# A graph network on one core: batch norm 1 with half products, pairwise sums in layer 2, and gathers moved between stages

### Which function is being tuned?

```python
def sage_conv(x, src, dst, Wl, Wr, b):
    n = x.shape[0]
    agg = jax.ops.segment_sum(x[src], dst, num_segments=n)
    deg = jax.ops.segment_sum(jnp.ones((src.shape[0],), x.dtype), dst, num_segments=n)
    agg = agg / jnp.clip(deg, 1.0)[:, None]
    return agg @ Wl.T + x @ Wr.T + b
...
    h = sage_conv(x, src, dst, Wl0, Wr0, b0)
    h = jax.nn.relu(batchnorm(h, g0, be0))
    res = h
    h = sage_conv(h, src, dst, Wl1, Wr1, b1)
    h = jax.nn.relu(batchnorm(h, g1, be1)) + res
    return sage_conv(h, src, dst, Wl2, Wr2, b2)
...
    x = _layernorm(x + _L0_gnn_ref(x, edge_index, ...), axis=-1)
    x = _layernorm(x + _L1_gnn_ref(x, edge_index, edge_type_32, 100000, ...), axis=-1)
```

### What does the change do?

Batch norm 1: the product of the transposed rows with `W0` (the node half above, the aggregate half below) and that with `W0_top` become two products of 64 rows each into two banks; VectorE copies one and adds the other, and ScalarE takes its ReLUs from the sum and from the upper half's bank. PE transposes two groups ahead, and multiplies by the halves one group ahead; SP loads ahead of the store of h0. The gathers of the relation weights move to layer 1, and `A_pre` holds three of every four groups instead of every second (`RING` is 4), so that layer 2 gathers the fourth. In layer 2 `PairSums` replaces `GroupSums`: products within pairs of tiles, a carry from pair to pair, and the kept rows of all tiles in SBUF; x1 is added by adding the identity to the own weights once. The diff, cut (a line of "..." marks what is left out; declarations of buffers and semaphores are among it):

```diff
+class PairSums:
...
+    def __init__(self, makers, dst_rows, dst_col, prev_last, width, sums=None):
+        sb, psum, sem, ring = makers
...
+        self.dst_tile = sb("run_dst_tile", [P, 2, GROUP], I32)
+        self.R = sb("run_R", [P, 2, 2, 3, P])
+        self.Q = sb("run_Q", [P, 2, 2, 2 * P])
+        self.kept = sb("run_kept", [P, 2, J, width])
+        self.sums = sums if sums is not None else psum("run_sums", 2)
...
+    def start_vector(self, eng):
+        eng.memset(self.kept[:, 1, J - 1, :], 0.0).then_inc(self.copied, 1)
+        eng.sem_inc(self.read, 2)
+    def select(self, eng, g, slot, turn):
+        eng.wait_ge(self.loaded[slot], 16 * turn + 16)
+        for i in range(2):
+            first, second = self.dst_tile[:, slot, 2 * i * P:(2 * i + 2) * P], self.dst_tile[:, slot, (2 * i + 1) * P:(2 * i + 2) * P]
+            t = g * J + 2 * i
+            eng.tensor_scalar(self.R[:, slot, i, 0:2, :].rearrange("p k c -> p (k c)"), first, cols(self.dst_col, t, 1), None,
+                              ALU.is_equal).then_inc(self.selected, 1)
+            eng.tensor_scalar(self.R[:, slot, i, 2, :], second, cols(self.dst_col, t + 1, 1), None,
+                              ALU.is_equal).then_inc(self.selected, 1)
+            eng.tensor_scalar(self.Q[:, slot, i, :], first, cols(self.prev_last, t, 1), None,
+                              ALU.is_equal).then_inc(self.selected, 1)
+    def place(self, i, k):
+        return self.sums[:, i, k * self.width:(k + 1) * self.width]
+    def add(self, eng, g, slot, i, message):
+        pair = 2 * g + i
+        eng.wait_ge(self.selected, 6 * g + 3 * i + 3)
+        if pair >= 2:
+            eng.wait_ge(self.copied, pair)
+        eng.matmul(self.place(i, 0), self.R[:, slot, i, 0, :], message(2 * i), start=True, stop=False)
+        eng.matmul(self.place(i, 1), self.R[:, slot, i, 1, :], message(2 * i), start=False, stop=False)
+        eng.matmul(self.place(i, 1), self.R[:, slot, i, 2, :], message(2 * i + 1), start=False, stop=False)
+    def carry(self, eng, g, slot, i):
+        eng.wait_ge(self.copied, 2 * g + i + 1)
+        last = self.kept[:, slot, 1, :] if i else self.kept[:, 1 - slot, J - 1, :]
+        for k in range(2):
+            ins = eng.matmul(self.place(i, k), self.Q[:, slot, i, k * P:(k + 1) * P], last, start=False, stop=k == 1)
+        ins.then_inc(self.summed, 1)
+    def keep(self, eng, g, slot, i):
+        eng.wait_ge(self.summed, 2 * g + i + 1)
+        if i == 0:
+            eng.wait_ge(self.read, g + 1)
+        eng.tensor_copy(self.kept[:, slot, 2 * i:2 * i + 2, :],
+                        self.sums[:, i, 0:2 * self.width].rearrange("p (k f) -> p k f", k=2)).then_inc(self.copied, 1)
+    def means(self, eng, g, slot, to, weight_col):
+        eng.wait_ge(self.copied, 2 * g + 3)
+        eng.tensor_tensor(to, self.kept[:, slot], cols(weight_col, g * J, J).unsqueeze(2).to_broadcast([P, J, self.width]),
+                          ALU.mult).then_inc(self.read, 1)
...
+        W_TILES = R_TILES // 2
+        rel_W = keep("rel_W", [P, W_TILES, OUT])
+        weight_rows = rel_weights.rearrange("r i o -> (r i) o")
         with ExitStack() as ctx:
...
-                loop_from(eng, 2, E_GROUPS, 2, gather)
+                for h in range(2, E_GROUPS):
+                    gather(h, h % 2, h // 2)
+                    for n in range((h - 2) * W_TILES // (E_GROUPS - 2), (h - 1) * W_TILES // (E_GROUPS - 2)):
+                        weights(n)
+                eng.wait_ge(w_got, 16 * W_TILES)
             @block.tensor
             def _(eng):
...
-        PRE = range(0, E_GROUPS, 2)
+        PRE = [g for g in range(E_GROUPS) if g % RING < 3]
         early = ExitStack()
...
-        weight_rows = rel_weights.rearrange("r i o -> (r i) o")
         A_pre = early.enter_context(nc.sbuf_tensor("A_pre", [P, len(PRE) * J, HID], F32))
...
                 def group(g, slot, turn):
-                    if not isinstance(g, int) or g + 1 < E_GROUPS:
-                        store_h0(g + 1, (slot + 1) % 2)
                     if not isinstance(g, int) or g + 3 < E_GROUPS:
                         eng.wait_ge(s_A, g + 2)
                         load(g + 3, (slot + 1) % 2)
+                    if not isinstance(g, int) or g + 1 < E_GROUPS:
+                        store_h0(g + 1, (slot + 1) % 2)
                     eng.wait_ge(s_copy, g + 1)
                     eng.dma_start(at(h1_dst, g), h1[:, slot, :]).then_inc(h1_stored[slot], 16)
...
             @block.gpsimd
             def _(eng):
-                for n in range(R_TILES // 2):
-                    eng.indirect_dma_start(rel_W[:, n, :], None, weight_rows,
-                                           bass.IndirectOffsetOnAxis(ap=weight_row[:, n:n + 1], axis=0))\
-                        .then_inc(w_got, 16)
                 for k, g in enumerate(PRE):
                     for j in range(J):
                         t = g * J + j
                         eng.indirect_dma_start(A_pre[:, k * J + j, :], None, agg1,
                                                bass.IndirectOffsetOnAxis(ap=slot_idx[:, t:t + 1], axis=0))\
                             .then_inc(a_got, 16)
-                eng.wait_ge(w_got, 16 * (R_TILES // 2))
                 eng.wait_ge(a_got, 16 * len(PRE) * J)
             @block.tensor
...
                     ins.then_inc(s_A, 1)
-                def first(g):
+                def first(g, slot):
                     eng.wait_ge(c_z, g + 2)
-                    eng.wait_ge(c_h0, g + 1)
-                    eng.matmul(pH0[:], W0[:], zT[:], start=True, stop=True).then_inc(s_H0, 1)
                     eng.wait_ge(c_v0, g + 1)
-                    eng.matmul(pV0[:], W0_top[:], zT[:], start=True, stop=True).then_inc(s_V0, 1)
+                    eng.wait_ge(c_z0, g + 1)
+                    eng.matmul(pV0[:], W0[0:IN], zT[0:IN, slot, :], start=True, stop=True)
+                    eng.matmul(pG0[:], W0[IN:], zT[IN:, slot, :], start=True, stop=True).then_inc(s_halves, 1)
                 def second(g, slot):
                     eng.wait_ge(c_h0, g + 2)
...
                     eng.matmul(pV1[:], Wr1T[:], h0v[:, slot, :], start=True, stop=True).then_inc(s_V1, 1)
                 def group(g, slot, turn):
-                    more = not isinstance(g, int) or g + 1 < E_GROUPS
-                    if more:
-                        turn_rows(g + 1, *later(slot, turn, 1, 2))
+                    if not isinstance(g, int) or g + 2 < E_GROUPS:
+                        turn_rows(g + 2, *later(slot, turn, 2, 2))
+                    if not isinstance(g, int) or g + 1 < E_GROUPS:
+                        first(g + 1, (slot + 1) % 2)
                     second(g, slot)
-                    if more:
-                        first(g + 1)
                 turn_rows(0, 0, 0)
-                first(0)
-                loop(eng, LAST, 2, group)
-                group(LAST, LAST % 2, LAST // 2)
+                turn_rows(1, 1, 0)
+                first(0, 0)
+                loop(eng, E_GROUPS - 2, 2, group)
+                for g in range(E_GROUPS - 2, E_GROUPS):
+                    group(g, g % 2, g // 2)
             @block.scalar
             def _(eng):
...
                     eng.sem_inc(h0_stored[slot], 16)
-                def group(g, slot, turn):
+                def copy_z(g, slot):
                     eng.wait_ge(s_Z, g + 1)
-                    eng.activation(zT[:], pZ[:], ACT.Copy).then_inc(c_z, 1)
+                    eng.activation(zT[:, slot, :], pZ[:], ACT.Copy).then_inc(c_z, 1)
+                def copy_a(g, slot):
                     eng.wait_ge(s_A, g + 1)
                     eng.activation(aT[:, slot, :], pA[:], ACT.Copy).then_inc(c_a, 1)
-                    eng.wait_ge(s_H0, g + 1)
+                def relus(g, slot, turn):
+                    eng.wait_ge(c_z0, g + 2)
                     eng.wait_ge(h0_stored[slot], 16 * turn + 16)
-                    eng.activation(h0[:, slot, :], pH0[:], ACT.Relu, bias=SH0D, scale=SC0).then_inc(c_h0, 1)
-                    eng.wait_ge(s_V0, g + 1)
+                    eng.activation(h0[:, slot, :], z0[:, slot, :], ACT.Relu, bias=SH0D, scale=SC0).then_inc(c_h0, 1)
                     eng.activation(h0v[:, slot, :], pV0[:], ACT.Relu, bias=SH0D, scale=SC0).then_inc(c_v0, 1)
-                loop(eng, E_GROUPS, 2, group)
+                def group(g, slot, turn):
+                    if not isinstance(g, int) or g + 2 < E_GROUPS:
+                        copy_z(g + 2, slot)
+                    if not isinstance(g, int) or g + 1 < E_GROUPS:
+                        relus(g + 1, *later(slot, turn, 1, 2))
+                    if not isinstance(g, int) or g + 2 < E_GROUPS:
+                        eng.wait_ge(s_H1, g + 1)
+                        copy_a(g + 2, slot)
+                for g in range(2):
+                    copy_z(g, g)
+                    copy_a(g, g)
+                relus(0, 0, 0)
+                loop(eng, E_GROUPS - 2, 2, group)
```

(124 more changed lines are left out.)

### What did one profiled run look like?

How to read it: one execution, slowest core, us unless ns; L and a number is a source line. 1 busy time by engine, 2 the same in 40 slices (tenths; PEclk the granted TensorE clock), 3 DMA queues, 4 the chain that set the end, 5 groups by cost and what they waited for, 6 DMA issues and landing times. The chain is left out here.

```text
span 2771.8 us, 56699 instructions
## 1 busy us (share of the span) xinstructions
PE 2425.6 (88%) x14347; PEld 1809.1 (65%) x14347; DVE 1798.7 (65%) x6151; ACT 1374.8 (50%) x5453; POOL 1718.1 (62%) x1824
## 2 busy tenths in 40 slices
PE   2798999897999999899969999977777899999995
PEld 0786878784555555444438888865555677777775
DVE  2556655754555555333348888868888788888885
ACT  0111111113555555444424444437888777777773
POOL 0777767753444444477747777747777477777534
PEclk9999999998999999999989999989999999999995
DMA  4776857676888888677867787756666666766652
GB/s 149 188 208 164 219 153 216 183 197 188 266 267 268 267 266 267 186 216 219 234 198 213 226 233 230 227 168 169 174 177 171 164 191 190 194 180 187 183 151 60
DMA packets 544538, 554.89 MB, mean 200 GB/s; under 512 B 173850, under 2 KB 388089, under 8 KB 543379
## 3 DMA queue, kind: packets, MB, share of 16 engines
q1 hardware_dynamic: 345969, 340.35, 40.4%
q10 hardware_dynamic: 143520, 150.69, 17.9%
q0 software_dynamic: 54848, 61.56, 10.5%
HBM read 338.40 MB, written 215.16 MB: 200 GB/s over the span
## 5 line engine op out<-in xcount | busy, mean ns | idle before, releaser
L1358 POOL DMA_INDIRECT layer_Z<-agg,layer_idx x196 | 186.3, 951 | 270.2 <-DMA layer_Z<-x_src 221.5
L876 ACT ACTIVATE sums_xT<-sums_pRel,b_pair 128x256 f32<-128x256 f32 x196 | 92.6, 473 | 471.6 <-PE sums_pRel L940 461.5
L2401 POOL DMA_INDIRECT out<-tail_M,out_idx x196 | 198.0, 1010 | 134.5 <-issue 128.7
L1487 DVE BATCH_NORM_STATS2 statD<-layer_pH 128x512 f32 (+1 forms) x196 | 136.7, 697 | 218.4 <-PE layer_pH L1383 218.4
L2377 POOL DMA_INDIRECT tail_A<-agg,tail_ue x228 | 218.1, 957 | 91.3 <-issue 75.5
L1794 PEld LDWEIGHTS tail_pU<-U_h,tail_dh 128*128 128x128 f32 x1568 | 240.5, 194 | 21.7
L859 POOL DMA_INDIRECT sums_Z<-in_x,sums_dst_i x196 | 200.6, 1023 | 79.5 <-issue 62.2
L2389 POOL DMA_INDIRECT tail_M<-msg_by_rel,rel_pos x196 | 190.6, 972 | 87.1 <-issue 57.6
L1794 PE MATMUL tail_pU<-U_h,tail_dh 128*128 128x128 f32 x1568 | 241.5, 277 | 0.0
L1779 PE MATMUL tail_dH<-tail_dh,tail_Wr1s 128*128 128x512 f32 x392 | 213.5, 628 | 31.8 <-DVE tail_dh L1870 29.5
L1790 PE MATMUL tail_pU<-U_x,tail_xT 128*128 128x256 f32 (+1 forms) x784 | 238.3, 386 | 1.3 <-DVE tail_dh L1870 1.2
(11 more groups left out here) (367 smaller groups left out, 6553.1 us busy)
## 6 DMA issues: line engine op xcount, KB each, us to landing
h_dense<-layer_h0d SPq DMA_DIRECT2D x195, 256.0 KB, 3.7
tail_dh<-h_dense ACTq DMA_DIRECT2D x187, 256.0 KB
layer_run_dst_tile<-dst_flat SPq DMA_DIRECT2D x98, 256.0 KB
h_dst<-bn_h SPq DMA_DIRECT2D x98, 256.0 KB
sums_xd<-in_x SPq DMA_DIRECT2D x195, 128.0 KB
xT_dense<-sums_xT ACTq DMA_DIRECT2D x195, 128.0 KB
layer_xT<-xT_dense SPq DMA_DIRECT2D x195, 128.0 KB
out<-tail_o SPq DMA_DIRECT2D x195, 128.0 KB
```

The costliest lines, as they stand in the source:

```text
L1358: eng.indirect_dma_start(Z[:, slot, j, IN:P], None, agg0, bass.IndirectOffsetOnAxis(ap=idx[:, slot, j:j + 1], axis=0))\
L2401: eng.indirect_dma_start(out, bass.IndirectOffsetOnAxis(ap=out_idx[:, t:t + 1], axis=0), M[:, t, :], None, bounds_check=N_NODES - 1, oob_i ...
```

### How long did it take before?

| what | before |
|---|---|
| median of 3 runs | 2772.16 us (2772.15 to 2777.36) |
| the profiled execution, its time and its span | 2773.47 us, 2771.8 us |
| mean granted clock of TensorE | 0.966 |
| PE, DVE, ACT, POOL busy | 88%, 65%, 50%, 62% |
| DMA over the span | 554.89 MB, mean 200 GB/s |

### What did the forecast say?

The prediction took TensorE as nearly full in batch norm 1 (besides load waits) and layer 2, with transfers limiting batch norm 1's gain. It summed 2772 - 34 (batch norm 1) - 32 (layer 2) + 4 (layer 1) = 2710 us, range 2688 to 2738.

### Did it help?

The kernel now needs 0.56% less time.

The changed kernel takes 2757.95 us (median of 4 runs, 2754.73 to 2763.92) against 2773.70 us of before (4 runs, 2772.15 to 2777.36): ratio 0.9944, 95% interval 0.9923 to 0.9965, a gain of 16 us. It lies outside the predicted range (2688 to 2738), on the slow side. The prediction had given a change this small, under 2%, a chance of 0.03.

What follows compares the result with a forecast made beforehand.

Steps and rivals of the forecast that it cites:

- batch norm 1 was to give 34 us: Batch norm 1: half products save 42 us of TensorE's time, loads behind stores take back some 8, 34 us gained.
- layer 2 was to give 32: Layer 2: fewer selecting products, less GpSimd gathering and one VectorE pass less, against another carry copy: 0.65 us times 49 groups.
- layer 1 was to lose 4: Layer 1: takes the weight gathers while its queues are 0.81 busy and TensorE is at its limit: 4 us lost.
- off the path: Batch norm 1: VectorE's join stays hidden, since the pair is made one group ahead and VectorE was busy 94 of 282 us.
- The pair of half products: Batch norm 1: two half-depth products start together and take the time of one, saving 0.86 us a group, 42 us.
- Waits for loads that queue behind the stores: Batch norm 1: loads still queue behind the stores and take back some 8 us of the gain.
- The bandwidth that the prediction worked out: Batch norm 1: 61 MB would fill 283 us at 216 GB/s; 245 us needs 250 GB/s at nearly 0.9 busy.
- Ten selecting products became six: Layer 2: ten selecting products of 64 columns a group become six, saving about 0.9 us of some 8.
- The way to the other side: Doubled carry chain through VectorE stretches layer-2 groups by 0.6 us, transfers hold batch norm 1: 2800 us; slower had chance 0.03.

### Why was the prediction wrong?

Forecast were 2710 us, 62 us gained; measured were 2757.95 us, 16 gained. The direction was right, the size four times too large. In the profiles batch norm 1 was to give 34 us and gave about 5; layer 2 was to give 32 and gave 14; layer 1 was to lose 4 and lost none.

**The main cause: the join was put off the path, and it is the path.** The prediction said that the pair of half products is made one group ahead, so VectorE's copy and add of its two banks stay off the path. Being one group ahead gives no slack when the work closes a loop. The next pair needs the banks and the transposes of the next group, and both wait for the end of this pair's chain: pair 1.06 us, copy and add 1.4, two ReLUs and the aggregate copy on ScalarE 2.0, aggregate transposes 0.6, with the hand-overs 5.32 us a group in the stretch without gathers. TensorE's own work is 4.70 us. Shown on the chip: with the stage's stores issued by ScalarE instead of SyncE, so that no load was waited for, a group took 5.37 us; with ScalarE's second ReLU put behind the aggregate copy as well, which moves the transposes out of the loop and changes no work, it took 4.75 us, and the kernel 2728.93 us, inside the predicted range. With one of the join's two passes left out instead (and with it the aggregate's half of the result), it took 4.70. Busy shares hid this: VectorE was busy 56% of the stage, ScalarE 44%, and TensorE showed 57.24 of 60 us busy in the stretch without gathers, though 4.70 us of work in a pitch of 5.32 is 88%.

**The pair of half products was mis-sized.** The prediction let two half products take the time of one full product, 0.85 us, and gain 0.86 a group. They do start together (1372.10 and 1372.11 us), but the next product starts 1.06 us after them, so the products themselves gain 0.65 us. TensorE's own time gains only about 0.45, since 0.1 us more passes ahead of a pair and the full product behind it takes 0.96 us instead of 0.86. The row it was read from, at 903.01 us, showed the second pass of the pair alone. The rows around it, from layer 1 of the kernel before, had to be read too:

```profile
902.48 0.69 PE L1377 MATMUL layer_pH<-layer_xT,W_top 64*128 64x512 f32 x1
...
903.53 1.12 PE L1383 MATMUL layer_pH<-layer_h0d,Wr1T 128*128 128x512 f32 x2
...
904.50 1.02 PE L1396 MATMUL layer_pHE<-layer_zT,W 128*128 128x512 f32 x2
```

From the pair to the next product it is 1.05 us here, and 0.97 from that to the one after. With full products put back alone, which counts the node half twice, the kernel took 2782.4 us, 24 us more than changed: without the half products, the new order would have been slower than the kernel before. The Trainium skill, "TensorE: Matmul & The Clock Gate", Part 3 (The mechanism), gives packed products the span of one and about 4 ns for each further tile; the starts agree (10 ns apart), the span does not (1.06 against 0.86 us), and here the measurement decides. "TensorEngine Tiling (Array Packing)", Key Properties, also in the Trainium skill, says that changing the tiling mode drains TensorE, which would fit the extra time ahead of, in and behind the pair, about 0.4 us in all; no run here isolates it.

**The loads cost what was said.** Waits for loads that queue behind the stores were to take back 8 us, a figure without a sum behind it, so that its fit is in part luck. Putting the stores on ScalarE's queue took 7.6 us off the 48 groups. SyncE issues in order, so the loads of later groups stood behind an h1 store that waits for VectorE. The bandwidth that the prediction worked out beside it was no limit: with the stores moved and the ReLU behind the copy the stage ran at 276 GB/s, 0.93 of the DMA engines busy, without TensorE waiting.

**The start of the stage was left out.** TensorE now transposes two groups before its first pair, and the first h1 copy comes 13.2 us after the first transposes instead of 7.8. That is 5.4 us once, a third of what the whole change gained; a part comes back at the end, where the last two groups take 4.21 and 3.43 us.

**Layer 2: the count of products was right, their place was not.** Ten selecting products became six, counted as 0.9 us saved and 0.65 net. But two of the four carried products now come directly after them, ahead of the second layer's products, so eight stand where ten stood, 1.84 us instead of 2.28: 0.44 us. The kept copy and the means that read it stand in the same round, and VectorE spends 0.13 us more there, from the residual's sum to the copy of the messages (2.44 us instead of 2.31). The net is 0.3 us a group, 14 us in all. With the sums of before put back alone the stage took 382.8 us, as before the change, so the relief of GpSimd and the shorter output sum are worth nothing there by themselves. With the message copy moved from VectorE to ScalarE a group took 7.38 us instead of 7.7 and the kernel 2744.25 us: the round through VectorE's order is the limit.

**Layer 1 took the weight gathers for nothing.** The stage lasts 478.3 us before and after, and 476.6 to 478.7 in the seven other profiles, with the DMA engines 0.83 instead of 0.81 busy: GpSimd's issue and the queues had room.

The way to the other side that the prediction named (slower through the carry chain and transfers, 2800 us) did not come: the second carry hides behind the second layer's products. Its kind of reason, a chain through engines that are not full, was nevertheless the right one; it was looked for in the wrong stage.

### What carries over to other kernels?

Before work is called off the path because it is done a group ahead, follow one round from an instruction to the same instruction of the next group, through every engine, buffer and order of issue. If the round is longer than the busiest engine's work, the round is the pitch, and then the order of two activations can be worth as much as a saved product (0.62 us against 0.65 here). Count moved work by where it lands in the round, and add the time to fill a deeper pipeline.

### What did the runs show of the hardware?

- Two products of 64 rows and 512 float32 columns on the two halves of the array started 10 ns apart and held TensorE 1.06 us, against 0.86 us for one of 128 rows. Ahead of them 0.20 us passed from the last transpose instead of 0.11, and the full product behind them took 0.96 us instead of 0.86. So a pair is 1.6 times as fast as two full products by itself, and saves 0.45 us of TensorE's time where it stands between full ones, not 0.86.
- The DMA engines sustained 276 GB/s at 0.93 busy for a 40 us stretch, with indirect gathers of 512-byte rows beside contiguous loads and stores, without a wait on TensorE; the kernel before moved 213 GB/s in the same window.
- When a gather of the first stage landed late, TensorE stood idle for 5.2 us (231.7 to 236.9 us of the changed kernel's trace). The granted clock was 1.00, the level of 2.4 GHz, from 225 to 231 us, and 0.50, the level of 1.2 GHz, from 237 to 242, and the ten products (20 records) after the pause took 4.50 us instead of 2.35.
